# Row maxima taken for pairs of heads in buffers shared with the scores, and causal blocks by halves

**Trace summary.** The page is one execution under the profiler, slowest core; times in us unless marked ns, Lnnn a source line. Parts: engine busy times, 40 slices in busy tenths (PEclk is TensorE's granted clock), DMA queues, the critical chain, the costliest instruction groups (busy, mean ns, idle before and its releaser), DMA issues. The chain is left out here.

```text
span 374.8 us, 9395 instructions; the slowest of 8 cores (370.1 to 374.8 us)
## 1 busy us (share of the span) xinstructions
PE 316.7 (84%) x3018; PEld 150.7 (40%) x3018; DVE 234.7 (63%) x581; ACT 216.7 (58%) x358; POOL 79.4 (21%) x150
## 2 busy tenths in 40 slices
PE   6577997769999989999999899999996767676874
PEld 2226666424543333333334333334343433343442
DVE  0353856557779878898987897995327394144231
ACT  1066435155228777878785677877972644632554
POOL 4028118135200003000011160240001020122000
PEclk9778999699999999999999999999999889998598
DMA  6997322210212220000000000000000000000000
GB/s 140 293 302 256 92 80 109 103 67 0 80 69 109 106 83 1 2 3 2 3 2 2 2 3 2 2 3 0 3 2 2 1 2 1 2 0 3 0 3 28
DMA packets 6671, 18.35 MB, mean 49 GB/s; under 512 B 912, under 2 KB 2912, under 8 KB 6624
## 3 DMA queue, kind: packets, MB, share of 16 engines
q1 hardware_dynamic: 6128, 17.59, 14.3%
q10 hardware_dynamic: 496, 0.16, 0.2%
HBM read 15.84 MB, written 1.90 MB: 47 GB/s over the span
## 5 line engine op out<-in xcount | busy, mean ns | idle before, releaser
L1102 DVE TENSOR_REDUCE mpart<-ring 128x1 f32<-128x401 f32 x256 | 134.7, 570 | 25.0 <-PE ring L895 23.1
L1060 ACT ACTIVATE pT<-sT 128x1024 f32<-128x1024 f32 (+1 forms) x104 | 104.7, 1023 | 19.3 <-PE sT L911 17.7
L895 PE MATMUL ring<-Kst,Qu 64*128 64x401 f16 x256 | 76.0, 336 | 4.8 <-DVE mpart L1102 3.2
L926 PE MATMUL acc<-pT,v 128*9 128x256 f32 (+1 forms) x832 | 64.2, 381 | 0.1
L895 PEld LDWEIGHTS ring<-Kst,Qu 64*128 64x128 bf16 x256 | 22.6, 93 | 61.1 <-issue 55.6
L911 PE MATMUL sT<-Qs,Kst 64*128 64x256 bf16 (+1 forms) x416 | 46.3, 272 | 0.1
L911 PEld LDWEIGHTS sT<-Qs,Kst 64*128 64x128 f16 (+1 forms) x416 | 17.5, 95 | 12.6 <-issue 9.1
L926 PEld LDWEIGHTS acc<-pT,v 128*9 128x9 f32 (+1 forms) x832 | 12.5, 88 | 22.8 <-issue 22.5
L1695 DVE TENSOR_REDUCE c_nmax<-lring 128x2 f32<-128x256 f32 (+1 forms) x32 | 15.6, 550 | 9.3 <-PE lring L1404 9.3
L1394 PE MATMUL lring<-l_masks,identb 128*128 128x256 bf16 x64 | 11.3, 306 | 10.3 <-DVE c_nmax L1695 6.6
L1155 POOL TENSOR_TENSOR accS<-accS,rinv 128x256 f32<-128x256 f32 x8 | 5.8, 726 | 66.1 <-ACT rinv L1044 66.1
(11 more groups left out here) (342 smaller groups left out, 476.5 us busy)
## 6 DMA issues: line engine op xcount, KB each, us to landing
Kst<-kscr SPq DMA_DIRECT2D x32, 200.1 KB
xnat<-in_x_rows_dram SPq DMA_DIRECT2D x4, 512.0 KB, 13.6
xcols<-in_x_cols_dram SPq DMA_DIRECT2D x4, 512.0 KB, 16.3
ctxT<-in_ctx_cols_dram SPq DMA_DIRECT2D x2, 800.5 KB, 10.9
kscr<-khl SPq DMA_DIRECT2D x4, 400.2 KB
wt<-in_weights_dram SPq DMA_DIRECT2D x1, 576.0 KB, 16.7
cm<-in_const_mats_dram SPq DMA_DIRECT2D x1, 512.0 KB, 15.8
wp<-in_wp_dram SPq DMA_DIRECT2D x2, 256.0 KB, 9.4
```

Of the source, the lines that this page charges most:

```text
L895: mm(bank("UNIT", n)[:, 0:UCOL], Qu[b][64 * o:64 * o + 64, 2 * q + i, P * half:P * half + P], keys.Kst[b][64 * o:64 * o + 64, 2 * q + i, 4 ...
L926: ins = mm(acc[32 * i:32 * i + HD + 1, 0:L], keys.v9[b][0:r, kt, 4 * q + i, :], pT[s % PBUF][0:r, i % 2, L * (i // 2):L * (i // 2) + L], s ...
L1060: activation(pT[s % PBUF][0:r, :, :], sT[s % 2][0:r, :, :], ACT.Exp).then_inc(exp_done, 1)
L1102: v.tensor_reduce(mpart[gr % 2][:, half, 2 * i + o, c:c + 1], bank("UNIT", n)[:, 0:UCOL], AX.X, ALU.max)\
```

**Timings so far.**

- time, median of 3 runs: 377.61 us (376.95 to 379.96)
- span of the profiled execution, slowest of 8 cores: 374.8 us
- spans of the cores: 370.1 to 374.8 us
- mean granted TensorE clock of the cores: 0.938 to 0.954
- busy: TensorE, VectorE, ScalarE, GpSimd: 316.7, 234.7, 216.7, 79.4 us

**Computes.**

```python
x = x + _L0_attn_ref(_layernorm(x), ...)              # gated Toeplitz mixing
x = x + _L0_xattn_ref(_layernorm(x), ctx_1024, ...)   # cross attention, below
x = x + _L0_ffn_ref(_layernorm(x), ...)               # FP4 blockwise, gate and up and down
x = x + _L1_attn_ref(_layernorm(x), ...)              # linear recurrence over time
x = x + _L1_xattn_ref(ctx_1024, ctx_1024, _layernorm(x), ...)   # causal attention
x = x + _L1_ffn_ref(_layernorm(x), ...)               # three products, tanh

# cross attention: x (16, 256, 128), context (16, 1601, 128), 16 heads of 8
q = layernorm(heads(x @ Wq)) * SCALE
k = layernorm(heads(x_context @ Wk))
attn = softmax(einsum('bhqd,bhkd->bhqk', q, k))
out = einsum('bhqk,bhkd->bhqd', attn, heads(x_context @ Wv))

# causal attention: the first 256 rows of the context, 16 heads of 8
scores = where(causal, einsum('bhqd,bhkd->bhqk', qp, kp) / sqrt(8), -inf)
out = einsum('bhqk,bhkd->bhqd', softmax(scores), vp)
```

**Change tried.** In the cross stage two units of the same half, key range and head pair become one item: two matmuls into the two banks of a double buffer, and one reduction over both. Scores and pairs take turns in three double buffers; while no scores run beside pairs or no pairs beside scores, two double buffers are used and the other two banks serve the small items, which otherwise share one bank. The order inside a step comes from a table of patterns (S scores, P pair, V values, X small items). Four of the stack items come later, and ScalarE takes them one step after their own. In the last stage a causal block of four banks is split into two of two banks, and the items follow a new written order. The first items beside the cross stage are written out at the same steps as before.

```diff
-UNITS = 32
+PAIRS = 16
 UCOL = 401
 LAG = 3
-RING = 3
 WARM = KT + LAG + 1
 VLAG = 2
+PATTERN = ("SPVX", "SPPVX", "SPVX", "SVX", "PSVPX", "SPVPX", "SPVX", "SVX", "PSPVX", "SPPVX", "SPVX", "SVXP", "SPVX")
+COPY = 2
+SHIFT_AT, DEN_AT, OUT_AT = 1, 3, 5
+STACKS = (46, 59, 61, 63)
 PBUF = VLAG + 1
-def units_of(step):
+def pairs_of(step):
     group, j = divmod(step, KT)
-    return range(UNITS * group + UNITS * j // KT, UNITS * group + UNITS * (j + 1) // KT) if 0 <= step < KT * GROUPS else range(0)
+    before = lambda k: sum(x.count("P") for x in PATTERN[0:k])
+    return range(PAIRS * group + before(j), PAIRS * group + before(j + 1)) if 0 <= step < KT * GROUPS else range(0)
+def pair_parts(n):
+    group, u = divmod(n, PAIRS)
+    return group, u // 8, u // 4 % 2, u % 4
...
+def behind(kind, n, step):
+    return kind in ('STACK',) and KT + LAG < step < TAIL
...
-        add(3 * KT + 2 * q, "STACK", 4 + q)
+        add(STACKS[q], "STACK", 4 + q)
     for gr in range(GROUPS):
-        add(KT * (gr + 1) + 1, "SHIFT", gr)
-        add(after_scores(gr, 3), "DEN", gr)
+        add(KT * (gr + 1) + SHIFT_AT, "SHIFT", gr)
+        add(after_scores(gr, DEN_AT), "DEN", gr)
         if gr % 4 == 3:
-            add(after_scores(gr, 5), "OUT", gr // 4)
+            add(after_scores(gr, OUT_AT), "OUT", gr // 4)
...
-        sT = [ps(f"sT{n}", [P, 2, KCH]) for n in range(2)]
-        ring = [ps(f"ring{n}", [P, KCH]) for n in range(RING)]
-        acc = ps("acc", [P, KCH])
-        unit_mm, unit_max, neg_max, max_split, score_mm, exp_done, pv_mm, acc_out, ready = (sem(n) for n in (
-            "unit_mm", "unit_max", "neg_max", "max_split", "score_mm", "exp_done", "pv_mm", "acc_out", "ready"))
+        slots = [ps(f"slot{n}", [P, 2, KCH]) for n in range(3)]
+        spare, acc = ps("spare", [P, KCH]), ps("acc", [P, KCH])
...
-            units = [("UNIT", u) for u in units_of(step)]
+            pairs = [("PAIR", n) for n in pairs_of(step)]
             s, v = score_step(step), score_step(step - VLAG)
-            scores = [("SCORES", s)] if s >= 0 else []
-            values = [("VALUES", v)] if v >= 0 else []
-            return scores + units[0:1] + values + units[1:2] + side.get(step, []) + units[2:]
-        spare = [sT[n][:, o, :] for n in range(2) for o in range(2)]
-        EARLY = [("KEY", n) for n in range(4, 8)] + [("VAR", n) for n in range(4, 8)] + [("VAL", n) for n in range(4, 8)] \
-            + [(kind, 0) for kind in ("CENTRE", "QMM", "QVAR", "QNAT")]
-        in_order = [x for step in range(first, last) for x in order(step) if x[0] in freed]
-        early, users = ([x for x in in_order if (x in EARLY) == e] for e in (True, False))
-        place = {x: (banks, use, i) for banks, use in ((spare, early), (ring, users)) for i, x in enumerate(use)}
+            out = []
+            for x in PATTERN[step % KT]:
+                if x == "P" and pairs:
+                    out.append(pairs.pop(0))
+                elif x == "S" and s >= 0:
+                    out.append(("SCORES", s))
+                elif x == "V" and v >= 0:
+                    out.append(("VALUES", v))
+                elif x == "X":
+                    out += side.get(step, [])
+            return out
...
+        def banks_of_program():
+            where, before, last, turn = {}, {}, {}, {}
+            for step in range(first, last_step):
+                for kind, n in order(step):
+                    if kind == "VALUES" or kind in WITHOUT_PE:
+                        continue
+                    wide = kind in ("PAIR", "SCORES")
+                    fill = step < KT + LAG or step >= TAIL
+                    if wide:
+                        choices, use = ((0, 1), "wide") if fill else ((0, 1, 2), "wide")
+                    elif fill:
+                        choices, use = (4, 5, 6), "small"
+                    else:
+                        choices, use = (6,), "small"
+                    k = turn[use] = turn.get(use, -1) + 1
+                    b = choices[k % len(choices)]
+                    mine = (2 * b, 2 * b + 1) if wide else (b,)
+                    where[kind, n] = b
+                    before[kind, n] = list(dict.fromkeys(last[m] for m in mine if m in last))
+                    for m in mine:
+                        last[m] = kind, n
+            return where, before
+        last_step = last
+        where, before = banks_of_program()
+        slot = lambda kind, n: slots[where[kind, n]]
         def bank(kind, n):
-            banks, use, i = place[kind, n]
-            return banks[i % len(banks)]
+            b = where[kind, n]
+            return spare if b == 6 else slots[b // 2][:, b % 2, :]
...
                 def bank_free(kind, n):
-                    banks, use, i = place[kind, n]
-                    if i >= len(banks):
-                        before, m = use[i - len(banks)]
-                        pe.wait_ge(freed[before], count(before, m))
+                    for x, m in before[kind, n]:
+                        pe.wait_ge(freed[x], count(x, m))
...
-                def unit(n):
-                    gr, u = divmod(n, UNITS)
+                def pair(n):
+                    gr, i, half, c = pair_parts(n)
                     b, q = divmod(gr, 4)
-                    i, half, c, o = u // 16, u // 8 % 2, u // 2 % 4, u % 2
-                    if u == 0:
+                    if n % PAIRS == 0:
                         if b == 0:
                             pe.wait_ge(keys.stacked[b][q], 16 * 4)
                         else:
                             pe.wait_ge(keys.stacked[b][0], 16 * 16)
                         pe.wait_ge(stack_in, gr + 1)
-                    mm(bank("UNIT", n)[:, 0:UCOL], Qu[b][64 * o:64 * o + 64, 2 * q + i, P * half:P * half + P],
-                       keys.Kst[b][64 * o:64 * o + 64, 2 * q + i, 400 * c:400 * c + UCOL],
-                       start=True, stop=True).then_inc(unit_mm, 1)
+                    for o in range(2):
+                        ins = mm(slot("PAIR", n)[:, o, 0:UCOL], Qu[b][64 * o:64 * o + 64, 2 * q + i, P * half:P * half + P],
+                                 keys.Kst[b][64 * o:64 * o + 64, 2 * q + i, 400 * c:400 * c + UCOL], start=True, stop=True)
+                    ins.then_inc(pair_mm, 1)
...
-                        for before, m in early[-len(spare):]:
-                            pe.wait_ge(freed[before], m + 1)
-                    need(pe, exp_done, s - 1)
                     for i in range(2):
                         for o in range(2):
-                            ins = mm(sT[s % 2][0:r, o, L * i:L * i + L],
+                            ins = mm(slot("SCORES", s)[0:r, o, L * i:L * i + L],
...
+                def copy(step):
+                    v = score_step(step - COPY)
                     if v >= 0 and v % KT == KT - 1:
                         gr = v // KT
                         act.wait_ge(pv_mm, v + 1)
                         need(act, out_mm, gr // 4)
                         nc.scalar.copy(accS[:, gr % 4, :], acc[:, 0:L]).then_inc(acc_out, 1)
+                for step in range(first, last + 1):
                     s = score_step(step)
                     if s >= 0:
                         r = rows(s % KT)
                         need(act, pv_mm, s - PBUF + 1)
                         act.wait_ge(score_mm, s + 1)
-                        activation(pT[s % PBUF][0:r, :, :], sT[s % 2][0:r, :, :], ACT.Exp).then_inc(exp_done, 1)
+                        activation(pT[s % PBUF][0:r, :, :], slot("SCORES", s)[0:r, :, :], ACT.Exp).then_inc(exp_done, 1)
+                    copy(step)
+                    for kind, n in side.get(step - 1, []):
+                        if behind(kind, n, step - 1):
+                            small(kind, n)
...
-                    for n in units_of(step):
-                        gr, u = divmod(n, UNITS)
-                        i, half, c, o = u // 16, u // 8 % 2, u // 2 % 4, u % 2
-                        dve.wait_ge(unit_mm, n + 1)
-                        v.tensor_reduce(mpart[gr % 2][:, half, 2 * i + o, c:c + 1], bank("UNIT", n)[:, 0:UCOL], AX.X, ALU.max)\
-                         .then_inc(unit_max, 1)
-                        if u == UNITS - 1:
-                            dve.wait_ge(unit_max, n + 1)
+                    for n in pairs_of(step):
+                        gr, i, half, c = pair_parts(n)
+                        dve.wait_ge(pair_mm, n + 1)
+                        v.tensor_reduce(mpart[gr % 2][:, half, 2 * i:2 * i + 2, c], slot("PAIR", n)[:, :, 0:UCOL], AX.X, ALU.max)\
+                         .then_inc(pair_max, 1)
+                        if n % PAIRS == PAIRS - 1:
+                            dve.wait_ge(pair_max, n + 1)
...
-    tops = lambda q: [("CMAX", (0, q, j)) for j in range(4)]
-    exps = lambda q: [[("CSHIFT", (0, q))], [("CEXP", (0, q, j)) for j in range(4)]]
...
+    half = lambda kind, n, q, j: [(kind, (n, q, j)), (kind, (n, q, j + 1))]
+    return [
```

(93 more changed lines are left out.)

12 lines of the change are left out of this document (8 added, 4 removed).

**Effect.** Faster: a run takes 4.3% less time than it did.

| | before | after |
|---|---|---|
| time, median | 378.78 us (376.95 to 383.62, 4 runs) | 361.57 us (359.37 to 363.80, 4 runs) |
| ratio to before | | 0.957, 95% interval 0.949 to 0.964 |
| spans of the cores | 370.1 to 374.8 us | 351.9 to 358.2 us |
| busy on the slowest core: TensorE, VectorE, ScalarE, GpSimd | 316.7, 234.7, 216.7, 79.4 us | 300.6, 221.5, 216.3, 80.0 us |

A forecast was written before the change was run, and what follows sets the result against it. The prediction took VectorE's maxima as the largest load of a nearly balanced cross stage. From 377.6 us it took 10 us for the cross stage and 2 us for the last stage, giving 366 us, range 356 to 377 us.

The forecast's parts named there:

- A pair's reduction takes 976 ns and saves 10 to 21 us of VectorE.: Cross stage: one reduction over 802 columns takes about 976 ns against 1,140 ns; 128 pairs save 10 to 21 us.
- 88 steps with both loads fall from 1.52 to 1.40 us, 10 us in all.: Cross stage, steps with both maxima and exponentials: estimated 1.40 us a step instead of 1.52, 10 us less over 88 steps.
- The shared rotation makes ScalarE and VectorE wait for each other, 385 us.: Cross stage: a step near 1.6 us adds 8 us, giving about 385 us; chance 0.13 for slower by over 1%.
- One bank for small items.: Cross stage: items other than scores and pairs have one bank instead of a share of three; no size given.
- Halved blocks of the last stage bring 2 us.: Last stage: halved blocks need two banks at once, against TensorE's 10.3 us wait before the mask products; 2 us less.

**Why the prediction was right in its sum and wrong in its parts.**

The forecast was 366 us; 361.6 us was measured, 16 to 17 us less than before. That the sum came so near is in part luck: one term was twice too large, and two others, one of them not counted at all, were too small.

**The main cause is that the two products of a pair now run at the same time in TensorE, whose list was the longest in the cross stage, and that double buffers which pairs and scores use in turn give them the room for it.** Before, TensorE was busy for all 28.4 us from the first maximum to the first exponential and for 133.6 of the 141.5 us from there to the last maximum (VectorE for 121.8 of these); its 256 products for the maxima covered 76.0 us over the span, after the change 43.4 us. In these two stretches the change gained 11.9 us (169.9 to 158.0 us). (The last stage gave 5.3 us more, and the end of the cross stage cost 0.7.) With everything of the change but two reductions to a pair they still took 161.5 us, so all but the single reduction gave 8.4 us.

Three more kernels carry this. With the two products of a pair apart the stretches took 190.2 us. With the products two by two but in the old ring of three single banks they took 175.9 us; of 128 pairs only 54 ran at once there, as the second product often had to wait for a bank. With double buffers but one of them kept for the pairs, and nine warming products more, they took 237.0 us, with a granted clock of 0.80 in the second. So neither part alone gained anything over the two stretches. The kernel with the products apart also holds its buffers longer, so its loss is not the overlap alone; in the first stretch, where waits are short, it is 5.7 us for 20 pairs, or 0.28 us a pair. Of the 8.4 us up to 1.5 us is the fewer warming products of the first steps, which only keep TensorE at work (14 at 0.11 us, an estimate). How much of the rest comes from the pattern of the steps and the later stack items was not tried by itself.

- *A pair's reduction takes 976 ns and saves 10 to 21 us of VectorE.* It takes 990 ns in the mean and saves 12.9 us: right. The forecast took VectorE's saving for the source of the gain. It was worth 3.5 us, which is what putting the second reduction back cost. The row that it read, VectorE idle for 25.0 us before its maxima and 23.1 us of that for TensorE's products, spoke for TensorE's list as the limit.
- *88 steps with both loads fall from 1.52 to 1.40 us, 10 us in all.* This is the step that failed. The stretch took 141.5 us before and 136.2 us after, 1.61 and 1.55 us a step: 5.3 us. The base was read from one window of 50 us, and the gain from VectorE's load, although TensorE's list is longer: of the 141.5 us before TensorE was busy 133.6, VectorE 121.8, ScalarE 107.4, and of the 136.2 us after 121.5, 110.9 and 106.3. VectorE's busy time fell by 10.9 us, and 5.6 us of it came back as idle time.
- *Nothing was counted for the fill*, the steps before the first exponential. It fell from 28.4 to 21.8 us, the largest single term. TensorE is busy in all of it before (28.40 of 28.40 us), on a list of products for the maxima, warming products and key projections; the row of the page with 256 such products and 76.0 us of cover held the clue. Products apart bring the fill back to 27.5 us, two reductions to 22.3, nine more warming products to 22.4 us.
- *The shared rotation makes ScalarE and VectorE wait for each other, 385 us.* It did not come. Its price was also added up wrongly: 1.02 us and half a microsecond are 1.52 us, the step of the forecast's base, and not 1.6. After the change TensorE waited 5.0 us for exponentials before pairs and 2.6 us for maxima before scores. With two double buffers for the scores and one for the pairs, instead of the rotation, the kernel took 438.6 us.
- *One bank for small items.* TensorE waited 2.9 us for ScalarE before such items, in three waits of 0.9 to 1.0 us; what they cost is inside the 136.2 us and was not tried by itself.
- *Halved blocks of the last stage bring 2 us.* The size was too small: 5.3 us, of which 4.4 us with the halves alone. The mechanism is there: TensorE's wait before the mask products fell from 10.3 to 1.8 us with the halves. But the clock took part. Between the two output additions of the causal attention, where all of the gain and more shows (26.1 to 19.7 us), the granted clock was 0.80 before and 1.00 after on every core; TensorE's busy time is 3.4 us of the difference, its idle time 3.0 us. Earlier in the stage the clock was lower than before (0.94 to 0.88 on core 0) and no time was gained. Over the stage it is 0.89 before and 0.90 after on core 0, so the two about cancel.

Two rules of the Trainium skill bear on this. The page "TensorE: Matmul & The Clock Gate", in its Part 3 on packing small matmuls, says that products on different row groups run at once, their starts about 4 ns apart. The trace agrees: the two products start 3 to 6 ns apart in 124 of the 128 pairs on core 0, and two of 336 ns each keep TensorE 0.28 us, one alone 0.27 us. The page "VectorE: DVE Perf Modes", in its section on the errata, has 120 cycles plus one a column for a read from PSUM, at 0.96 GHz. An estimate from it is 543 ns for 401 columns and 960 ns for 802; the medians here are 571 and 994 ns, and where reductions follow each other closely the next one starts before the last has ended, as the last section shows.

**What to carry to other kernels.**

Ask of the same products whether the engine's busy time is their number times their time: 256 products of 336 ns that cover 76.0 us are mostly one at a time, and products on different halves of the rows can run two at a time, if they are next to each other in the list and both banks are free. Give both banks away as one buffer; here letting all users of such buffers take turns did far better than one buffer kept for one user. Split a block that wants most of a ring, so that half can be read while half is written, before changing any order; and cut the span into stretches by marker instructions before costing a change, since a stretch without the load that is thought to bind can hold the largest term.

**What the runs showed of the hardware.**

Reductions that follow each other without a gap cost less than their own duration, as the next one starts before the last has ended. In before, five over 401 columns ran in 2.52 us: one alone takes 571 ns, so each of the other four added 0.49 us:

```profile
203.89 2.52 DVE L1102 TENSOR_REDUCE mpart<-ring 128x1 f32<-128x401 f32 x5
```

In after two over 802 columns ran in 1.89 us; one alone takes 994 ns, so the second added 0.90 us:

```profile
111.85 1.89 DVE L1150 TENSOR_REDUCE mpart<-slot 128x2 f32<-128x802 f32 x2 [0.71 <-PE slot L936]
```

So one for two saves 148 ns (2 x 571 - 994) where they stand alone and about 0.08 us (2 x 0.49 - 0.90) where VectorE is the bottleneck, that is, where it would count most.

Two products on the two halves of the rows take the time of one only if nothing keeps the second one back: in double buffers the two started less than 60 ns apart in all 128 pairs, in a ring of three single banks in 54 of 128.

One kernel lost its clock in a stretch full of short waits: with one buffer for the pairs TensorE was idle for 55.8 of 212.8 us on core 0, in waits of at most 1.5 us for VectorE's maxima among others, and its granted clock was 0.80 in a stretch where the other kernels were at 0.98 to 1.00. No run separates the waits from what else this kernel changed.
